# Three f32r products of high and low parts for q, k and v in the first stage, with x turned two tiles ahead

## The chip, the cores and the metric

The kernel runs on one core of a Trainium2 chip. The metric is the device time of one execution in microseconds (us). TensorE is called PE here, VectorE DVE, ScalarE ACT, GpSimd POOL and SyncE SP.

## What is computed

Two branches read the same layer-normalised input, and their product is added to the input. The first is attention over all 1024 positions with 16 heads of 16; the second is two layers of windowed attention and a gated feed-forward. Only the head of the first branch is touched by this change:

```python
x = L0_attn_x                      # (4, 1024, 256), f32
xn = _layernorm(x, axis=-1)
...
qkv = jnp.einsum('bld,ed->ble', x, w_qkv)   # x is xn here, w_qkv is 768 x 256
q, k, v = jnp.split(qkv, 3, axis=-1)
...
q = _rope(q)
k = _rope(k)
...
s = _L0_attn_ref(xn, L0_attn_w_qkv, L0_attn_w_out)
g = _silu(_L0_ffn_ref(xn, ...))
x = x + s * g
return x
```

The turned `xn` (features on the partitions) is also what the second branch starts from; the kernel keeps it in `xnt`.

## The kernel before

The program is four stages that follow one another: `prepare_tokens`, `global_attention`, `local_layers` and `combine`. Each is one block in which every engine has its own stream of instructions, in the order in which the code is written; only semaphores tie the streams together. The change lies in `prepare_tokens`, the first stage, and nothing else in it is reordered.

That stage goes over four batches `i`, each of eight tiles `t` of 128 tokens. A chunk `c` is four tiles. Three bodies are built: one for batch 0, one in a hardware loop for batches 1 and 2, and one for batch 3.

For each tile, PE's `project` makes q and k together (`ps_qk`, L296, 128 x 512) and v (`ps_v`, L299, 128 x 256), each from two halves `k` of the 256 features, in plain f32. The tokens' columns of `xs` are the stationary operand, the weights `wqkv` the moving one. DVE's `rotate` (L208 to L210) applies the rotary table to `ps_qk`; POOL adds the two parts into `qkr` (L162); PE's `turn_qk` transposes `qkr` into `ps_t` (L307), one tile late, behind the next tile's `project`. ACT copies v out (L263) and casts `ps_t` to the high half of `split` (L269); DVE's `low` (L216) subtracts that from `ps_t` for the low half. SP stores `split` and `v_sb` to DRAM after every chunk.

The next batch is prepared in between. SP loads its x. DVE's `normalise` (L183, L187) takes the statistics behind `rotate` and `low` of tiles 1 and 4; POOL's `inverse_deviation` (L141, L143) makes 1/deviation behind its sums of tiles 1 and 4; DVE's `scale` (L195) writes `xn` behind tiles 3 and 6. PE's `turn_x` (L285) transposes a chunk of `xn` into `ps_x` by eight transposes: chunk 1 of the running batch behind `project` of tile 2, chunk 0 of the next batch behind `project` of tile 7. ACT's `take_x` (L252) then copies `ps_x` to `xs`, behind its copy of v of that tile and ahead of its cast of that tile. POOL copies `xs` to `xnt` (L150, L154).

The first product of a chunk waits for `take_x`:

```python
if t % 4 == 0:
    pe.wait_ge(xs_done, 4 * i + 2 * c + 2)
if t >= 2 or not first:
    pe.wait_ge(rope_sin, 8 * i + t - 1)
    pe.wait_ge(v_copied, 8 * i + t - 1)
```

The weights of the second branch (`wt.wqkv`, `wt.w1`, each a high and a low f32r tensor) already have their place in SBUF in this stage and are loaded only in the next one.

Of the kernel before, what the change touches and what calls it, by code (L numbers as in the profile page):

```python
# [21 lines left out]
P = 128  # L22
# [5 lines left out]
CH = 512  # L28
# [13 lines left out]
def prepare_tokens(nc, wt, x, wqkv_t, rope, ident_in, xnt, qs_dram, ks_dram, v_dram, stored):  # L42

    with ExitStack() as ctx:
# [5 lines left out]
        wqkv = sb("a_wqkv", [P, KD, 3 * D])  # L50
        table = sb("a_rope", [P, TILES, 2, G_DIM])
# [6 lines left out]
        xs = sb("xs", [P, 2, KD, CH])  # L58
# [20 lines left out]
        x_turned = sem("x_turned")  # L79
        xs_done = sem("xs_done")  # L80
        xnt_done = sem("xnt_done")
        qk_mm = sem("qk_mm")
# [7 lines left out]
        low_done = sem("low_done")  # L90

        with nc.Block() as block:
# [39 lines left out]
            def _(pool):  # L132
# [12 lines left out]
                def body(i, last):  # L145
                    for c in range(2):
                        pool.wait_ge(xs_done, 4 * i + 2 * c + 2)
                        apart(pool, pool_passed)
                        for k in range(KD):
                            nc.gpsimd.tensor_copy(xnt[:, k, bass.ds(2 * i + c, 1), 1:].rearrange("p o n -> p (o n)"),  # L150
                                                  xs[:, c, k, :]).then_inc(xnt_done, 1)
                        if c == 0:

                            nc.gpsimd.tensor_copy(xnt[:, :, bass.ds(2 * i + 1, 1), 0:1].rearrange("p k o n -> p k (o n)"),  # L154
                                                  xs[:, 0, :, CH - 1:]).then_inc(xnt_done, 1)
                        for t in range(4 * c, 4 * c + 4):
                            pool.wait_ge(rope_sin, 8 * i + t + 1)
                            if t >= 2:
                                pool.wait_ge(qk_turned, 8 * i + t - 1)
                            elif not isinstance(i, int) or i:  # L160
                                pool.wait_ge(qk_turned, 8 * i + t - 1)
                            nc.gpsimd.tensor_tensor(qkr[:, t % 2, :], roped[:, t % 2, :], turned[:, t % 2, :],  # L162
                                                    ALU.add).then_inc(rope_sum, 1)
                            if not last and t in (1, 4):
                                inverse_deviation(i + 1, t // 4)
# [13 lines left out]
            def _(dve):  # L179
# [38 lines left out]

                def body(i, first, last):
                    for t in range(TILES):  # L220
                        rotate(i, t, first)
# [15 lines left out]
                dve.wait_ge(consts_in, 48)  # L237
                body(0, True, False)
# [5 lines left out]
            def _(act):  # L244
                def take_x(i, c, first):
                    if not first:

                        act.wait_ge(xnt_done, 5 * i + 2 * c - 2)
                        act.wait_ge(v_mm, 8 * i + 4 * c - 4)
                    act.wait_ge(x_turned, 2 * (2 * i + c) + 2)  # L250
                    for k in range(KD):
                        nc.scalar.copy(xs[:, c, k, :], ps_x[k][:, :]).then_inc(xs_done, 1)  # L252

                def body(i, first, last):
                    if first:
                        take_x(i, 0, True)
                    for t in range(TILES):
# [8 lines left out]
                        if t == TILES - 1 and not last:  # L266
# [4 lines left out]

                body(0, True, False)
# [5 lines left out]
            def _(pe):  # L278
                def turn_x(i, c, first):
                    pe.wait_ge(xn_done, 8 * i + 4 * c + 4)  # L280
                    if c or not first:
                        pe.wait_ge(xs_done, 4 * i + 2 * c)
# [5 lines left out]
                def project(i, t, first):  # L288
# [6 lines left out]
                    for k in range(KD):  # L295
                        mm = nc.tensor.matmul(ps_qk[t % 2][:, :], xs[:, c, k, s], wqkv[:, k, 0:2 * D], start=(k == 0), stop=(k == KD - 1))  # L296
                    mm.then_inc(qk_mm, 1)
                    for k in range(KD):
                        mm = nc.tensor.matmul(ps_v[t % 2][:, 0:D], xs[:, c, k, s], wqkv[:, k, 2 * D:], start=(k == 0), stop=(k == KD - 1))  # L299
# [10 lines left out]
                def body(i, first, last):  # L310
                    if first:
                        turn_x(i, 0, True)
                    for t in range(TILES):
# [3 lines left out]
                        if t == TILES - 1 and not last:  # L317
# [8 lines left out]
                pe.wait_ge(consts_in, 48)  # L326
                body(0, True, False)
# [1538 lines left out]
```

## Time and profile before

| | us |
|---|---|
| median of 3 runs | 2339.86 |
| lowest, highest | 2337.14, 2340.36 |
| the profiled execution | 2328.96 |
| its span, first to last instruction | 2327.2 |

Engines over the whole span: PE is busy 94% of it, DVE 70%, ACT 59%, POOL 26%. The mean granted TensorE clock is 0.971 of full speed. The first stage takes the first 139 us of the span, up to the last instruction of DVE in it, and SP's last stores are issued by 145 us.

The profile tells four things that are used below. A timeline lists the instructions of each engine in order of time, equal neighbours in one row, with the idle time ahead of a row and what ended it. A listing by line gives the number and the mean duration of a kind of instruction. A table of stretches gives each engine's busy time and the clock. A matmul's row lasts until its result is out, so that the distance between starts, not the duration, is the time that it takes of PE. A plain f32 matmul stands in the trace as two records.

### The profile page before, as it was taken

The numbers are of one execution on the slowest core, as the hardware profiler recorded it, in microseconds if no ns is written. First come the engines' busy times: TensorE is split into PE (matmuls) and PEld (weight loads), VectorE is DVE, ScalarE is ACT, GpSimd is POOL, SyncE is SP. The second block draws the span as 40 slices with busy tenths as digits, with TensorE's granted clock in tenths as the row PEclk, the third lists the DMA queues.
The fourth block names the chain that finished last, engine by engine and source line by source line (L and its number), as shares of the span: only waits on it lengthen the run. The fifth ranks groups of instructions, "written<-read, shape, count | busy, mean of one in ns | idle before, by whom it ended". The sixth has DMA issues, their size and how long they took to land. (4 is left out here: it accounts for less than half of the span.)

```text
span 2327.2 us, 43427 instructions
## 1 busy us (share of the span) xinstructions
PE 2195.7 (94%) x14592; PEld 1288.5 (55%) x14592; DVE 1621.7 (70%) x3789; ACT 1380.5 (59%) x2551; POOL 610.5 (26%) x490
## 2 busy tenths in 40 slices
PE   7869999999999979899999999899999999999976
PEld 4533333333333336566666666666666676676644
DVE  5768999999999936655666666556666656666534
ACT  2215888888888845555655555555555565565533
POOL 3521200000000024333332333332432333333201
PEclk9977999999999989999999999999999999999988
DMA  4585122211112022200000000000100000000303
GB/s 135 183 252 159 52 64 65 65 56 60 57 53 63 29 80 103 88 10 1 1 0 0 0 0 0 27 1 10 36 1 1 1 0 0 0 0 0 108 1 109
DMA packets 76984, 108.96 MB, mean 47 GB/s; under 512 B 14204, under 2 KB 49360, under 8 KB 76752
## 3 DMA queue, kind: packets, MB, share of 16 engines
q1 hardware_dynamic: 76864, 107.30, 14.4%
q8 instruction: 82, 1.34, 0.3%
q14 instruction: 38, 0.31, 0.0%
HBM read 68.74 MB, written 43.95 MB: 48 GB/s over the span
## 5 line engine op out<-in xcount | busy, mean ns | idle before, releaser
L669 DVE TENSOR_REDUCE maxima<-ps_m 128x1 f32<-128x512 f32 x1024 | 629.1, 683 | 20.7 <-PE ps_m L549 16.6
L737 ACT ACTIVATE probs<-ps_st 128x1024 f32<-128x1024 f32 x512 | 521.1, 1025 | 161.7 <-PE ps_st L576 142.6
L549 PE MATMUL ps_m<-k_st,q_st 48*128 48x512 f32 x1024 | 392.4, 466 | 19.9 <-DMA k_st<-ks 15.6
L1355 ACT ACTIVATE l_probs<-l_probs,l_neg_max 128x256 f32<-128x256 f32 x512 | 254.0, 498 | 194.5 <-DVE l_neg_max L1514 194.5
L576 PE MATMUL ps_st<-q_st,k_st 50*128 50x512 f32 x1024 | 367.5, 444 | 2.0 <-DMA q_st<-max_rows 1.6
L592 PE MATMUL ps_o<-probs,v_st 128*32 128x256 f32 x4096 | 322.1, 392 | 0.1
L1514 DVE CUSTOM_DVE_ANT_1 l_probs<-ring,l_mask 128x256 f32<-128x256 f32 x384 | 140.0, 421 | 198.5 <-PE ring L1123 198.0
L576 PEld LDWEIGHTS ps_st<-q_st,k_st 50*128 50x128 f32 x1024 | 154.5, 186 | 194.0 <-issue 173.8
L1334 ACT COPY p_turned<-ring 128x512 f32<-128x512 f32 x256 | 140.4, 599 | 163.7 <-PE ring L1083 163.6
L1042 POOL TENSOR_SCALAR clipped<-sumsq 128x16 f32<-128x16 f32 x64 | 16.2, 253 | 766.9 <-DVE sumsq L1481 766.9
L549 PEld LDWEIGHTS ps_m<-k_st,q_st 48*128 48x128 f32 x1024 | 166.7, 190 | 53.3 <-DVE maxima L669 31.5
L1044 POOL TENSOR_TENSOR inv_norm<-clipped,halves 128x16 f32<-128x16 f32 x64 | 187.6, 2931 | 5.3
L592 PEld LDWEIGHTS ps_o<-probs,v_st 128*32 128x32 f32 x4096 | 84.1, 108 | 169.5 <-ACT probs L737 110.4
L1573 DVE SCALAR_TENSOR_TENSOR hidden<-ffn,b_l,gate 128x512 f32<-128x512 f32 x96 | 71.9, 749 | 147.2 <-PE ffn L1137 72.3
L1137 PE MATMUL ffn<-hidden,w_l 128*128 128x512 f32 x384 | 172.6, 600 | 0.0
L1526 DVE TENSOR_SCALAR l_probs<-l_probs,l_inv_total 128x256 f32<-128x256 f32 x512 | 166.3, 388 | 4.5
L1046 POOL TENSOR_TENSOR rope_a<-rope_a,rope_b 128x1024 f32<-128x1024 f32 x64 | 157.0, 2453 | 0.0
L1083 PE MATMUL ring<-l_ident,l_probs 128*128 128x128 f32 x1024 | 142.2, 280 | 13.6 <-DVE l_probs L1526 13.6
L1095 PE MATMUL l_ps_o<-p_turned,v_ring 128*64 128x128 f32 x2048 | 149.5, 284 | 5.3 <-ACT p_turned L1334 5.3
L1137 PE MATMUL ffn<-f_high,w_high 128*128 128x512 f32 x352 | 148.1, 421 | 5.7 <-DVE f_low L1564 5.6
L1095 PEld LDWEIGHTS l_ps_o<-p_turned,v_ring 128*64 128x64 f32 x2048 | 110.2, 138 | 66.0 <-issue 53.3
L508 POOL TENSOR_TENSOR max_hl<-row_max,zeros 128x16 fp32r<-128x16 f32 x32 | 7.1, 222 | 531.8 <-DVE row_max L678 531.8
(156 smaller groups left out, 3864.7 us busy)
## 6 DMA issues: line engine op xcount, KB each, us to landing
qs<-split SPq DMA_DIRECT2D x16, 512.0 KB, 3.5
ks<-split SPq DMA_DIRECT2D x16, 512.0 KB, 5.1
q_st<-qs SPq DMA_DIRECT2D x64, 128.0 KB, 2.5
k_st<-ks SPq DMA_DIRECT2D x64, 128.0 KB, 3.1
o<-o_sb SPq DMA_DIRECT2D x32, 256.0 KB, 2.3
hidden<-o SPq DMA_DIRECT2D x17, 256.0 KB, 6.6
x_in<-in_L_attn_x_dram SPq DMA_DIRECT2D x8, 512.0 KB, 5.6
v<-v_sb SPq DMA_DIRECT2D x16, 256.0 KB, 4.7
```

What stands on the lines that cost most here:

```text
L549: nc.tensor.matmul(bank(base, use)[:, :], q_st[u][r, qt * P:(qt + 1) * P], k_st[u][r, h * CH:(h + 1) * CH], start=True, stop=True).then_in ...
L576: mm = nc.tensor.matmul(ps_st[j][:, h * CH:(h + 1) * CH], k_st[u][r, kt * P:(kt + 1) * P], q_st[u][r, h * CH:(h + 1) * CH], start=True, st ...
L592: mm = nc.tensor.matmul(ps_o[r:r + 32, q], v_st[:, kt, 2 * u + j, :], probs[:, kt % 4, j, h * CH + q.start:h * CH + q.stop], start=(kt == ...
L669: nc.vector.tensor_reduce(maxima[:, par, side(e), tile + e // 4, e % 2:e % 2 + 1], bank(base, k + e)[:, :], AX_X, ALU.max).then_inc(m_used, 1)
L737: nc.scalar.activation(probs[:, kt % 4, j, :], ps_st[j][:, :], ACT.Exp, scale=float(G_DIM) ** -0.5).then_inc(exp_done, 1)
L1044: nc.gpsimd.tensor_tensor(inv_norm[:, :], clipped[:, :], halves[:, :], ALU.pow).then_inc(inv_done, 1)
L1046: nc.gpsimd.tensor_tensor(rope_a[:, :, :], rope_a[:, :, :], rope_b[:, :, :], ALU.add).then_inc(added, 1)
L1083: mm = nc.tensor.transpose(ring[(PT + p) % 2][:, (2 * j + s) * P:(2 * j + s + 1) * P], probs[:, 2 * p + j, s * P:(s + 1) * P], wt.ident[:, :])
L1095: mm = nc.tensor.matmul(ps_o[j * HDIM:(j + 1) * HDIM, p * P:(p + 1) * P], v_ring[:, slot, head * HDIM:(head + 1) * HDIM], p_turned[:, p % ...
L1137: mm = nc.tensor.matmul(ffn[bank][:, :], a, b, start=(n == 0), stop=(n == len(operands) - 1))
L1355: nc.scalar.activation(probs[:, head, :], probs[:, head, :], ACT.Exp, bias=neg_max[:, head:head + 1], scale=-1.0, accum_out=total[:, head: ...
L1526: ins = nc.vector.tensor_scalar(probs[:, head, :], probs[:, head, :], inv_total[:, head:head + 1], None, ALU.mult)
```

## The change

`project` takes three f32r products for each half of the features in place of one f32 product: high x with high weights, high x with low weights, low x with high weights. The parts of the weights are made once, at the start: ACT casts `wqkv` into `wt.wqkv[0]`, DVE subtracts that from `wqkv` into `wt.wqkv[1]`. PE now waits for them ahead of its first `turn_x`. The parts of x are made for every chunk: `take_x` makes four copies of `ps_x` in place of two, the f32 one straight into `xnt` and a cast into `xs_high`, and DVE's new `x_low` subtracts the one from the other into memory that belongs to `wt.w1[0]`. POOL's copies to `xnt` go away but for the edge column.

`turn_x` and `take_x` for the next batch move from tile 7 to tile 6. Chunk 1 of the running batch is still turned behind tile 2. `x_low` stands at the head of tiles 3 and 7 on DVE, ahead of their `rotate`. `xs_done`, for which the first product of a chunk waits, now counts `x_low`.

```diff
+        w_parts = [w[:, :, 0:3 * D] for w in wt.wqkv]
...
-        xs = sb("xs", [P, 2, KD, CH])
+        xs = [sb("xs_high", [P, 2, KD, CH], F32R), wt.w1[0][:, :, 0:2 * CH].rearrange("p k (c n) -> p c k n", c=2)]
...
+        TERMS3 = [(k, a, b) for k in range(KD) for a, b in ((0, 0), (0, 1), (1, 0))]
...
                     for c in range(2):
-                        pool.wait_ge(xs_done, 4 * i + 2 * c + 2)
-                        apart(pool, pool_passed)
-                        for k in range(KD):
-                            nc.gpsimd.tensor_copy(xnt[:, k, bass.ds(2 * i + c, 1), 1:].rearrange("p o n -> p (o n)"),
-                                                  xs[:, c, k, :]).then_inc(xnt_done, 1)
...
+                def x_low(i, c):
+                    for k in range(KD):
+                        dve.wait_ge(xs_high, 4 * i + 2 * c + k + 1)
+                        src = xnt[:, k, bass.ds(2 * i + c, 1), 1:].rearrange("p o n -> p (o n)")
+                        nc.vector.tensor_tensor(xs[1][:, c, k, :], src, xs[0][:, c, k, :], ALU.subtract).then_inc(xs_done, 1)
+
                 def body(i, first, last):
+                    if first:
+                        x_low(i, 0)
                     for t in range(TILES):
+                        if t == 3:
+                            x_low(i, 1)
+                        if t == TILES - 1 and not last:
+                            x_low(i + 1, 0)
                         rotate(i, t, first)
...
                 dve.wait_ge(consts_in, 48)
+                for k in range(KD):
+                    dve.wait_ge(w_high, k + 1)
+                    nc.vector.tensor_tensor(w_parts[1][:, k, :], wqkv[:, k, :], w_parts[0][:, k, :], ALU.subtract).then_inc(w_low, 1)
...
                 def take_x(i, c, first):
                     if not first:
 
-                        act.wait_ge(xnt_done, 5 * i + 2 * c - 2)
                         act.wait_ge(v_mm, 8 * i + 4 * c - 4)
                     act.wait_ge(x_turned, 2 * (2 * i + c) + 2)
                     for k in range(KD):
-                        nc.scalar.copy(xs[:, c, k, :], ps_x[k][:, :]).then_inc(xs_done, 1)
+                        nc.scalar.copy(xnt[:, k, bass.ds(2 * i + c, 1), 1:].rearrange("p o n -> p (o n)"), ps_x[k][:, :]).then_inc(xnt_done, 1)
+                        nc.scalar.copy(xs[0][:, c, k, :], ps_x[k][:, :]).then_inc(xs_high, 1)
...
+                act.wait_ge(consts_in, 48)
+                for k in range(KD):
+                    nc.scalar.copy(w_parts[0][:, k, :], wqkv[:, k, :]).then_inc(w_high, 1)
...
-                    for k in range(KD):
-                        mm = nc.tensor.matmul(ps_qk[t % 2][:, :], xs[:, c, k, s], wqkv[:, k, 0:2 * D], start=(k == 0), stop=(k == KD - 1))
+                    for n, (k, a, b) in enumerate(TERMS3):
+                        mm = nc.tensor.matmul(ps_qk[t % 2][:, :], xs[a][:, c, k, s], w_parts[b][:, k, 0:2 * D], start=(n == 0), stop=(n == len(TERMS3) - 1))
                     mm.then_inc(qk_mm, 1)
...
-                        if t == TILES - 1 and not last:
+                        if t == TILES - 2 and not last:
                             turn_x(i + 1, 0, False)
...
                 pe.wait_ge(consts_in, 48)
+                pe.wait_ge(w_low, KD)
```

v is changed in the same way as q and k (L299), and ACT's `take_x` for the next batch goes from `TILES - 1` to `TILES - 2` as PE's `turn_x` does.

How the streams stand. On DVE, batch 0 from tile 1's statistics to tile 3's `scale`, before: `stats` and `moments` are `normalise`, `roped` and the two `turned` are `rotate`, `split` is `low`, `xn` is `scale`.

```order
L187 BN_AGGR moments<-stats 128x2 x4
L208 TENSOR_TENSOR roped<-ps_qk,a_rope 128x512
L209 TENSOR_TENSOR turned<-ps_qk,a_rope 128x32x8
L210 TENSOR_TENSOR turned<-ps_qk,a_rope 128x32x8
L216 TENSOR_TENSOR split<-ps_t,split 128x4x128
L208 TENSOR_TENSOR roped<-ps_qk,a_rope 128x512
L209 TENSOR_TENSOR turned<-ps_qk,a_rope 128x32x8
L210 TENSOR_TENSOR turned<-ps_qk,a_rope 128x32x8
L216 TENSOR_TENSOR split<-ps_t,split 128x4x128
L195 TENSOR_SCALAR xn<-x_in,moments,rstd 128x256 x4
```

The same place on DVE now (`w_high` is the memory of `wt.w1[0]`, which holds low x):

```order
L192 BN_AGGR moments<-stats 128x2 x4
L213 TENSOR_TENSOR roped<-ps_qk,a_rope 128x512
L214 TENSOR_TENSOR turned<-ps_qk,a_rope 128x32x8
L215 TENSOR_TENSOR turned<-ps_qk,a_rope 128x32x8
L221 TENSOR_TENSOR split<-ps_t,split 128x4x128
L228 TENSOR_TENSOR w_high<-xnt,xs_high 128x512 x2
L213 TENSOR_TENSOR roped<-ps_qk,a_rope 128x512
L214 TENSOR_TENSOR turned<-ps_qk,a_rope 128x32x8
L215 TENSOR_TENSOR turned<-ps_qk,a_rope 128x32x8
L221 TENSOR_TENSOR split<-ps_t,split 128x4x128
L200 TENSOR_SCALAR xn<-x_in,moments,rstd 128x256 x4
```

Two subtractions stand between `low` of tile 1 and `rotate` of tile 3, and whatever they wait for keeps that `rotate` and all behind it.

On ACT, the end of batch 0 before, from the copy of v of tile 6 on:

```order
L263 COPY v_sb<-ps_v 128x256
L269 CAST split<-ps_t 128x4x128
L263 COPY v_sb<-ps_v 128x256
L252 COPY xs<-ps_x 128x512 x2
L269 CAST split<-ps_t 128x4x128
```

And now:

```order
L283 COPY v_sb<-ps_v 128x256
L271 COPY xnt<-ps_x 128x512
L272 CAST xs_high<-ps_x 128x512
L271 COPY xnt<-ps_x 128x512
L272 CAST xs_high<-ps_x 128x512
L289 CAST split<-ps_t 128x4x128
L283 COPY v_sb<-ps_v 128x256
L289 CAST split<-ps_t 128x4x128
```

The copies of x, now four, stand ahead of the cast of tile 6 instead of tile 7's.

## Rows read from the trace of the kernel before

**Rows 1.** Table of stretches: us, each engine's busy us, clock, DMA share, GB/s

```profile
100.00:120.00 20.00, 17.43 (x79) 11.35 (x78) 13.13 (x32) 5.28 (x12) 9.27 (x11) 1.00 0.57 207
```

**Rows 2.** Timeline, PE alone, two tiles of batch 2: start us, us, engine, line, instruction

```profile
86.81 1.88 PE L296 MATMUL ps_qk<-a_wqkv,xs 128*128 128x512 f32 x4
88.53 1.03 PE L299 MATMUL ps_v<-a_wqkv,xs 128*128 128x256 f32 x4
89.40 1.04 PE L285 MATMUL ps_x<-a_ident,xn 128*128 128x128 f32 x8
90.27 0.60 PE L307 MATMUL ps_t<-a_ident,qkr 128*128 128x128 f32 x4
90.71 1.88 PE L296 MATMUL ps_qk<-a_wqkv,xs 128*128 128x512 f32 x4
```

**Rows 3.** Timeline, first product of batches 0, 2 and 3, and DVE's last instruction

```profile
15.72 3.78 PE L296 MATMUL ps_qk<-a_wqkv,xs 128*128 128x512 f32 x4 [1.16 <-ACT xs L252]
...
79.01 3.45 PE L296 MATMUL ps_qk<-a_wqkv,xs 128*128 128x512 f32 x4 [2.12 <-ACT xs L252]
...
110.13 1.98 PE L296 MATMUL ps_qk<-a_wqkv,xs 128*128 128x512 f32 x4 [1.93 <-ACT xs L252]
...
138.23 0.69 DVE L216 TENSOR_TENSOR split<-ps_t,split 128x512 fp32r<-128x512 f32 x1 [1.46 <-ACT split L269]
```

**Rows 4.** Timeline, the start of the stage

```profile
12.61 1.94 PE L285 MATMUL ps_x<-a_ident,xn 128*128 128x128 f32 x8 [12.61 <-DVE xn L195]
12.79 1.52 DVE L195 TENSOR_SCALAR xn<-x_in,moments,rstd 128x256 f32<-128x256 f32 x4 [0.32 <-POOL rstd L143]
```

**Rows 5.** Timeline, f32r products of the third stage, at full and at low clock

```profile
1510.38 0.63 PE L1070 MATMUL ps_q<-wqkv_high,h_high 128*128 128x512 f32 x1
1510.81 0.63 PE L1070 MATMUL ps_q<-wqkv_low,h_high 128*128 128x512 f32 x1
...
1527.66 0.40 PE L1070 MATMUL ps_v<-wqkv_high,h_low 128*128 128x512 f32 x1
1527.90 0.39 PE L1070 MATMUL ps_v<-wqkv_high,h_high 128*128 128x512 f32 x1
```

**Rows 6.** Groups by line and shape, DVE: xcount, busy us, mean ns, idle before

```profile
L1564 DVE TENSOR_TENSOR f_low<-hidden,f_high 128x512 fp32r<-128x512 f32 x32 | 20.5, 681 | 0.0
```

**Rows 7.** Timeline, DVE beside POOL: `scale` twice, and two products of the last stage

```profile
95.15 1.96 DVE L195 TENSOR_SCALAR xn<-x_in,moments,rstd 128x256 f32<-128x256 f32 x4
95.27 1.37 POOL L150 COPY xnt<-xs 128x512 f32 x2
...
105.58 1.37 DVE L195 TENSOR_SCALAR xn<-x_in,moments,rstd 128x256 f32<-128x256 f32 x4
...
2312.74 1.27 POOL L1734 TENSOR_TENSOR gated<-s_late,silu 128x512 f32<-128x512 f32 x1 [0.17 <-ACT silu L1725]
2313.25 1.30 DVE L1743 TENSOR_TENSOR gated<-wqkv_low,silu 128x512 f32<-128x512 f32 x1
```

**Rows 8.** Timeline, the second half of batch 2 on DVE, POOL and ACT

```profile
98.89 1.39 DVE L183 BATCH_NORM_STATS2 stats<-x_in 128x6 f32<-128x256 f32 x4
...
100.74 0.66 DVE L208 TENSOR_TENSOR roped<-ps_qk,a_rope 128x512 f32<-128x512 f32 x1
...
102.57 0.68 DVE L208 TENSOR_TENSOR roped<-ps_qk,a_rope 128x512 f32<-128x512 f32 x1
...
103.99 1.27 POOL L162 TENSOR_TENSOR qkr<-roped,turned 128x512 f32<-128x512 f32 x1 [0.39 <-DVE turned L210]
...
108.24 0.59 ACT L269 CAST split<-ps_t 128x512 fp32r<-128x512 f32 x1 [3.03 <-PE ps_t L307]
...
108.72 0.38 ACT L263 COPY v_sb<-ps_v 128x256 f32<-128x256 f32 x1
...
108.99 1.09 ACT L252 COPY xs<-ps_x 128x512 f32<-128x512 f32 x2
```

**Rows 9.** Table of stretches, the start of the second stage, columns as in rows 1

```profile
160.00:170.00 10.00, 10.00 (x18) 4.75 (x17) 10.00 (x18) 0.00 (x0) 0.86 (x4) 0.50 0.91 262
```

More of the change, by code:

```diff
@@ L79, in prepare_tokens @@
         x_turned = sem("x_turned")
+        w_high, w_low = sem("a_w_high"), sem("a_w_low")
+        xs_high = sem("xs_high")
         xs_done = sem("xs_done")
         xnt_done = sem("xnt_done")
+        edge_done = sem("edge_done")
         qk_mm = sem("qk_mm")
@@ L146, in body @@
                     for c in range(2):
-                        pool.wait_ge(xs_done, 4 * i + 2 * c + 2)
-                        apart(pool, pool_passed)
-                        for k in range(KD):
-                            nc.gpsimd.tensor_copy(xnt[:, k, bass.ds(2 * i + c, 1), 1:].rearrange("p o n -> p (o n)"),
-                                                  xs[:, c, k, :]).then_inc(xnt_done, 1)
                         if c == 0:
+                            pool.wait_ge(xnt_done, 4 * i + 2)
+                            apart(pool, pool_passed)
                             nc.gpsimd.tensor_copy(xnt[:, :, bass.ds(2 * i + 1, 1), 0:1].rearrange("p k o n -> p k (o n)"),
-                                                  xs[:, 0, :, CH - 1:]).then_inc(xnt_done, 1)
+                                                  xnt[:, :, bass.ds(2 * i, 1), CH:].rearrange("p k o n -> p k (o n)")).then_inc(edge_done, 1)
                         for t in range(4 * c, 4 * c + 4):
@@ L281, in turn_x @@
                     if c or not first:
-                        pe.wait_ge(xs_done, 4 * i + 2 * c)
+                        pe.wait_ge(xs_high, 4 * i + 2 * c)
                     for k in range(KD):
@@ L294, in project @@
                         pe.wait_ge(v_copied, 8 * i + t - 1)
-                    for k in range(KD):
-                        mm = nc.tensor.matmul(ps_qk[t % 2][:, :], xs[:, c, k, s], wqkv[:, k, 0:2 * D], start=(k == 0), stop=(k == KD - 1))
+                    for n, (k, a, b) in enumerate(TERMS3):
+                        mm = nc.tensor.matmul(ps_qk[t % 2][:, :], xs[a][:, c, k, s], w_parts[b][:, k, 0:2 * D], start=(n == 0), stop=(n == len(TERMS3) - 1))
                     mm.then_inc(qk_mm, 1)
-                    for k in range(KD):
-                        mm = nc.tensor.matmul(ps_v[t % 2][:, 0:D], xs[:, c, k, s], wqkv[:, k, 2 * D:], start=(k == 0), stop=(k == KD - 1))
+                    for n, (k, a, b) in enumerate(TERMS3):
+                        mm = nc.tensor.matmul(ps_v[t % 2][:, 0:D], xs[a][:, c, k, s], w_parts[b][:, k, 2 * D:], start=(n == 0), stop=(n == len(TERMS3) - 1))
                     mm.then_inc(v_mm, 1)
@@ L316, in body @@
                             turn_x(i, 1, first)
-                        if t == TILES - 1 and not last:
+                        if t == TILES - 2 and not last:
                             turn_x(i + 1, 0, False)
```

## The prediction

> **What bounds the kernel now.** I read the table of stretches first, then the timelines of the first stage. In a plain stretch of that stage PE is busy 17.4 of 20 us and every other engine less [rows 1], and PE's rows follow one another without a gap: a tile's q, k and v start at 86.81 and the transposes behind them at 89.40, 2.59 later; eight transposes of x take 0.87 and a tile's four 0.44 [rows 2]. So a tile costs PE 3.03 us, and a batch of eight with 16 transposes of x some 26.0. The first products of batches 0, 2 and 3 start at 15.72, 79.01 and 110.13 [rows 3], so that two batches took 63.29 and the next 31.12. What is missing between 26.0 and 31.1 is seen in the same rows: the first product of a batch waits some 2 us for ACT's copy of x, and then runs at the low clock in batch 2, 3.45 for what takes 1.88 otherwise [rows 2, 3]. DVE ends the stage at 138.92 [rows 3]. All that follows hangs on that end, so what the stage loses or gains moves the whole kernel.
>
> **The change, part by part.**
>
> Products. An f32r product of 512 columns starts 0.24 after the one before it at full clock, and 0.43 at the low one [rows 5]. I take 0.235: six for q and k cost 1.41, where f32 takes 1.72 (86.81 to 88.53) [rows 2]. No row shows an f32r product of 256 columns. Plain f32 at 256 takes half of what it takes at 512 (0.87 against 1.72) [rows 2], so I take half, 0.12, and 0.72 for six; as dear as 512 columns it would be 0.24 and 1.41. A gain beyond half has no row. So a tile's products cost 2.13 in place of 2.59.
>
> The start. PE now waits for the parts of the weights. ACT's casts need only the constants, which were there at 12.61, when PE began [rows 4]; ACT is idle then, so two casts are over before DVE is free. DVE ends its second `scale` at 12.79 + 1.52 = 14.31 [rows 4]. A subtraction of 512 columns takes 0.68 [rows 6]; two of 768 take, in proportion, 1.9, to 16.2. Then eight transposes at the low clock, 1.94 [rows 4], to 18.15; four copies of `ps_x` at 0.48 apart, the last 0.60, 2.04 (two take 1.09, and the cast is as long) [rows 8], to 20.2; the last subtraction, 0.7. The first product starts at about 20.95 in place of 15.72: **5.2 lost**. At the ends, casts that come late would add 1, and subtractions that hide behind `scale` would save 1.
>
> A batch now. PE alone would need 8 x (2.13 + 0.44) + 1.74 = 22.3. DVE needs 8 rotations with their low parts at 1.83 (100.74 to 102.57), two statistics at 1.85 (98.89 to 100.74) [rows 8], two `scale` at 1.3 to 1.9 [rows 7] and four new subtractions at 0.61 to 0.68: 23.7. Neither sets the pace alone, since both wait in turn. I follow the chain from the start of a batch's first product:
> - `rotate` of the last tile starts only when DVE is through with the subtractions. POOL's sum starts 1.42 behind it (102.57 to 103.99) and takes 1.27 [rows 8]. So PE's transposes of that tile start at 2.65, where PE was ready at 2.13. Then 0.49 + 2.13 + 0.44 + 2.13 + 0.87: the transposes of tile 1 start at **8.7**.
> - ACT gets them 0.63 later, casts (0.48 to the next), copies v (0.27) and makes its four copies, 2.04 [rows 8], to 12.1. The last subtraction adds 0.7 and some waiting: the fifth product starts at **12.95**. PE was ready near 11.7, so it waits over 1 us there, where it did not wait before.
> - DVE held `rotate` of tile 3 behind these subtractions. From 12.85 it has no more gaps: rotation and low part 1.85, `scale`, rotation and low part 1.85, statistics 1.85. `scale` here starts while POOL still sums tile 3. Beside POOL's copies it took 1.96 in place of 1.37 [rows 7], so I take 1.9. That is 20.3; with 1.42 + 1.27 the transposes of tile 5 start at **23.05**.
> - Again ACT: cast, v and four copies, to 26.5. DVE takes the low part of tile 5 (24.3 to 24.9), `scale` (to 26.2) and the two subtractions (to 27.5). The next batch starts at **27.55**, 1.3 after PE is ready.
>
> So a batch takes 27.6 in place of 31.1. POOL loses its two copies per chunk (1.37 for two [rows 7]), which lie beside other work: nothing but the cover for DVE changes. No DMA is added. SP waits for the same events, which come earlier, and behind its waits stand only its own stores and loads.
>
> The sum. The first product at 20.95. Batch 0 takes 27.6 and 1.3 more, as its first product and part of the second run at 0.43 for 512 columns [rows 5]; its end is 49.85. Two batches more: 105.05. The last one has no statistics and no `scale`: fifth product at 12.9, the eighth 8.3 later at 21.2, its q and k 1.6 later, then 1.42 + 1.27 and 2.0 for transposes, cast and low part: 27.5. The stage ends at 132.6 in place of 138.92, **6.3 earlier**. Nothing behind it is changed, so the profiled execution would take 2328.96 - 6.3 = 2322.7. That execution is 10.9 shorter than the median of the runs; set against the median, 2339.86 - 6.3 = **2333.6**.
>
> **A rule that speaks against it.** On the last stage's rows, POOL's two-operand product runs from 2312.74 to 2314.01, and DVE's product of two SBUF operands, started at 2313.25, ends only at 2314.55, 1.30 for what takes 0.68 elsewhere [rows 6, 7]. The Trainium skill, SBUF — State Buffer, "Who interferes with whom", says that a VectorE instruction with two SBUF inputs and a GpSimd instruction that reads SBUF exclude each other, the second one waiting for all of the first; the trace agrees. The new subtractions are of that kind and POOL's sums read SBUF, so they meet. In the chain above the first subtraction at tile 3 does meet a sum, at no cost, because the second one waits for ACT; the pair at tile 7 comes after the sum of tile 6 has ended (24.9).
>
> **The rivals.**
> - *The subtractions block on the path.* If one per chunk is held by a POOL sum, 1.30 - 0.68 = 0.62 for each of the seven chunks after the first is 4.3: 2337.9. For it: rows 7; against it: the times just given.
> - *`scale` is not held.* Then 0.6 less in three batches, 1.8: 2331.8. For it: POOL's sum is another instruction than the copies of rows 7.
> - *The clock falls at the new waits.* Before, it fell after a wait of 2.12 with only transposes ahead of it, and not after 1.93 [rows 3]; the waits are now 1.3 and over 1, with products in between. If each of three batches starts at the low clock, that costs 1.3 each, as in batch 0: 2337.5.
> - *A 256-column f32r product is as dear as a 512-column one.* A tile costs 0.69 more. The transposes of tile 1 come 1.55 later in each middle batch, some 2.2 in the first, and the last one, which PE then sets, loses 3.3: 8.6 in all, 2342.2.
> - *The clock stays low (slower than before).* In the second stage PE was busy all the time and yet at 0.50 of the clock [rows 9]. At the low clock a tile's products take 6 x 0.43 + 6 x 0.215 = 3.87 and its transposes 0.9, so a batch would take 42, 14.4 more. One such batch gives 2348. It decides from 0.44 of a batch on, some 18 us at the low clock. Against it: this stage's rows at full clock, with PE as busy.
> - That the change does not do what it says is part of the forecast: the wait for x at a batch's start goes from 2.1 to 1.3 only, and a wait at the fifth product is new.
>
> **How the numbers follow.** Forecast 0.48, with a range of its own from 2331 to 2336; blocked subtractions 0.14; `scale` not held 0.10; clock falls 0.11; dear 256 columns 0.08; low clock 0.09. A difference of 0.2%, 4.7 us, is about what a measurement of this kernel can tell from none: faster means below 2335.2. The forecast lies there in five sixths of its chance, 0.40, and `scale` not held adds 0.10: 0.50. Slower by 0.2% is the low clock, 0.09. The rest, 0.41, is the same. The range reaches down to 2328.5 (a start that loses 4.2 and batches 1 us shorter) and up over the dear products to 2342.5; the low clock is left out.
>
> **What would show it.** In the profile after: the first product at about 21; twelve products of a tile in 2.1; first products of batches 27.6 apart; the fifth product of a batch waiting over 1 us for DVE; the stage's end near 132.6. Wrong would be a 256-column product well off 0.12, subtractions well above 0.7, or 0.43 between the starts of f32r products of 512 columns and a lower clock in the table of stretches after the first two tiles.

## The result, and the profile after

The changed kernel takes 2326.66 us (median of 16 runs, 2320.78 to 2335.74), the kernel before 2337.4 beside it (16 runs, 2326.1 to 2340.36). The ratio is 0.9968, 95% interval 0.9953 to 0.9982: 7.5 us faster by the ratio, between 4.2 and 11.0; the two medians lie 10.7 apart. The profiled execution takes 2324.15, its span is 2322.1, 5.1 shorter than before. The sixteen executions of the changed kernel spread over 15 us, the longer ones at a lower mean granted clock (2320.78 at 0.973, 2335.74 at 0.965), so a profile shows one of them and not the median.

The timeline of the changed kernel, first stage, with the first products of the batches (20.97, 49.81, 77.69, 105.39), three of the fifth products, one wait between them and the last instruction of DVE; it answers to [rows 3, 4]:

```profile
14.24 1.81 DVE L257 TENSOR_TENSOR wqkv_low<-a_wqkv,wqkv_high 128x768 fp32r<-128x768 f32 x2
16.16 1.94 PE L308 MATMUL ps_x<-a_ident,xn 128*128 128x128 f32 x8 [16.16 <-DVE wqkv_low L257]
...
20.97 0.79 PE L319 MATMUL ps_qk<-wqkv_high,xs_high 128*128 128x512 f32 x1 [2.87 <-DVE w_high L228]
...
34.84 0.50 PE L319 MATMUL ps_qk<-wqkv_high,xs_high 128*128 128x512 f32 x1 [0.49 <-DVE w_high L228]
...
49.81 0.48 PE L319 MATMUL ps_qk<-wqkv_high,xs_high 128*128 128x512 f32 x1 [1.56 <-DVE w_high L228]
...
61.56 0.66 PE L330 MATMUL ps_t<-a_ident,qkr 128*128 128x128 f32 x4 [0.53 <-POOL qkr L167]
...
62.71 0.50 PE L319 MATMUL ps_qk<-wqkv_high,xs_high 128*128 128x512 f32 x1 [0.50 <-DVE w_high L228]
...
77.69 0.47 PE L319 MATMUL ps_qk<-wqkv_high,xs_high 128*128 128x512 f32 x1 [1.55 <-DVE w_high L228]
...
105.39 0.50 PE L319 MATMUL ps_qk<-wqkv_high,xs_high 128*128 128x512 f32 x1 [1.36 <-DVE w_high L228]
...
118.26 0.50 PE L319 MATMUL ps_qk<-wqkv_high,xs_high 128*128 128x512 f32 x1 [1.10 <-DVE w_high L228]
...
132.10 0.69 DVE L221 TENSOR_TENSOR split<-ps_t,split 128x512 fp32r<-128x512 f32 x1 [1.60 <-ACT split L289]
```

(The trace calls the low part of x `w_high`, after the tile whose memory it borrows.) The first product comes 5.25 later than before; the batches are 28.84, 27.88, 27.70 and 27.40 long, and the stage ends at 132.79 in place of 138.92, 6.13 earlier.

The table of stretches of the changed kernel, columns as in [rows 1]: the clock is 1.00 in both stretches, and from 60 on DVE is as busy as PE. (For the stage's first products their pace tells more than that column: in tile 0 those of 512 columns start 0.43 apart, 22.41 to 22.84, which is the pace at the low clock in [rows 5].)

```profile
20.00:60.00 40.00, 34.81 (x202) 29.93 (x203) 31.93 (x80) 13.18 (x31) 16.54 (x18) 1.00 0.38 133
60.00:120.00 60.00, 50.47 (x309) 42.80 (x308) 51.56 (x120) 23.98 (x54) 26.51 (x27) 1.00 0.61 210
```

DVE of the changed kernel, timeline: the low parts of x and `scale`, each beside a POOL sum (first two rows; POOL's sums start at 88.11 and 91.88) and free of one (the other rows); it answers to [rows 7]:

```profile
88.89 1.66 DVE L228 TENSOR_TENSOR w_high<-xnt,xs_high 128x512 fp32r<-128x512 f32 x2 [0.46 <-ACT xs_high L272]
...
92.33 1.97 DVE L200 TENSOR_SCALAR xn<-x_in,moments,rstd 128x256 f32<-128x256 f32 x4
...
102.76 1.38 DVE L200 TENSOR_SCALAR xn<-x_in,moments,rstd 128x256 f32<-128x256 f32 x4
104.05 1.28 DVE L228 TENSOR_TENSOR w_high<-xnt,xs_high 128x512 fp32r<-128x512 f32 x2
...
116.53 0.69 DVE L228 TENSOR_TENSOR w_high<-xnt,xs_high 128x512 fp32r<-128x512 f32 x1 [0.56 <-ACT xs_high L272]
117.51 0.69 DVE L228 TENSOR_TENSOR w_high<-xnt,xs_high 128x512 fp32r<-128x512 f32 x1 [0.29 <-ACT xs_high L272]
```

The last two rows are the pair at tile 3 of batch 3. No sum runs beside it (POOL's last one ended at 115.36), yet it takes 1.67 from 116.53 to 118.20, as long as the 1.66 beside a sum: its second subtraction waits for ACT's second cast.

In these two executions not all of the 6.13 reaches the end. In the second stage ACT takes the exponentials of one score tile after another, 2.16 apart at half clock and 1.23 at full. Timeline of ACT, the kernel before, around the return of the clock, and the 33rd score tile:

```profile
195.76 1.02 ACT L737 ACTIVATE probs<-ps_st 128x1024 f32<-128x1024 f32 x1 [1.14 <-PE ps_st L576]
197.92 1.02 ACT L737 ACTIVATE probs<-ps_st 128x1024 f32<-128x1024 f32 x1 [1.14 <-PE ps_st L576]
199.60 1.03 ACT L737 ACTIVATE probs<-ps_st 128x1024 f32<-128x1024 f32 x1 [0.66 <-PE ps_st L576]
...
231.45 1.03 ACT L737 ACTIVATE probs<-ps_st 128x1024 f32<-128x1024 f32 x1 [0.21 <-PE ps_st L576]
```

The same of the changed kernel:

```profile
182.56 1.94 ACT L761 ACTIVATE probs<-ps_st 128x1024 f32<-128x1024 f32 x2 [50.49 <-PE ps_st L600]
...
194.68 1.02 ACT L761 ACTIVATE probs<-ps_st 128x1024 f32<-128x1024 f32 x1 [1.14 <-PE ps_st L600]
196.35 1.03 ACT L761 ACTIVATE probs<-ps_st 128x1024 f32<-128x1024 f32 x1 [0.64 <-PE ps_st L600]
197.58 1.03 ACT L761 ACTIVATE probs<-ps_st 128x1024 f32<-128x1024 f32 x1 [0.21 <-PE ps_st L600]
...
226.97 1.03 ACT L761 ACTIVATE probs<-ps_st 128x1024 f32<-128x1024 f32 x1 [0.21 <-PE ps_st L600]
```

The clock returns 11.6 behind the first score tile before (187.96 to 199.60) and 13.8 behind it after. So one more tile is slow, and the lead is 5.40 at the first score tile and 4.48 at the 33rd. From there to the end of the span both take the same, 2095.7 and 2095.1.

### The profile page after: what moved, and what is told of

It reads as the page before. It is cut to its first block and busy times, and to the rows that moved or that the text cites. A ratio compares the mean times of both kernels' runs of the same rounds, so it can differ in the third digit from the quotient of the medians.

```text
span 2322.1 us, 43709 instructions
## 1 busy us (share of the span) xinstructions
PE 2179.7 (94%) x14720; PEld 1298.9 (56%) x14720; DVE 1634.6 (70%) x3807; ACT 1389.7 (60%) x2569; POOL 601.1 (26%) x474
## 5 line engine op out<-in xcount | busy, mean ns | idle before, releaser
L573 PEld LDWEIGHTS ps_m<-k_st,q_st 48*128 48x128 f32 x1024 | 167.0, 191 | 53.3 <-DVE maxima L693 31.4
```

The lines of the kernel that those rows point to most:

```text
L573: nc.tensor.matmul(bank(base, use)[:, :], q_st[u][r, qt * P:(qt + 1) * P], k_st[u][r, h * CH:(h + 1) * CH], start=True, stop=True).then_in ...
```

## The experiments

All profiled executions together. "Stage end" is DVE's last instruction of the first stage, "slow" the time from the first score tile to the first that comes faster than 2.16, "rest" the span behind the 33rd. In the expectations "pairs of score tiles" are these score tiles (two score products of 512 columns and one exponential).

| kernel | first product | stage end | first score tile | slow | 33rd | rest | ratio to before (95%) |
|---|---|---|---|---|---|---|---|
| before | 15.72 | 138.92 | 187.96 | 11.6 | 231.45 | 2095.7 | |
| changed | 20.97 | 132.79 | 182.56 | 13.8 | 226.97 | 2095.1 | 0.9968 (0.9953, 0.9982) |
| e1 early turn | 15.86 | 124.85 | 173.51 | 20.2 | 220.70 | 2096.1 | 0.9954 (0.9935, 0.9973) |
| e2 products alone | 21.01 | 147.26 | 196.26 | 33.6 | 248.95 | 2093.6 | 1.0036 (1.0019, 1.0052) |
| e3 start free | 17.58 | 130.05 | 178.32 | 9.4 | 220.81 | 2094.3 | 0.9941 (0.9919, 0.9963) |
| e5 low from PSUM | 20.12 | 128.63 | 178.46 | 31.4 | 230.21 | 2095.1 | 0.9949 (0.9930, 0.9969) |
| e7 in gaps | 17.49 | 124.90 | 173.57 | 36.2 | 227.24 | 2095.4 | 0.9932 (0.9909, 0.9955) |
| e8 plain first | 15.76 | 126.07 | 174.73 | 36.2 | 228.38 | 2095.3 | 0.9945 (0.9923, 0.9967) |
| e9 gaps filled | 17.46 | 125.43 | 191.57 | 0 | 231.72 | 2095.1 | 0.9991 (0.9978, 1.0003) |

**e1, the early turn alone.** Edit to the kernel before, on ACT and on PE:

```diff
-                        if t == TILES - 1 and not last:
+                        if t == TILES - 2 and not last:
```

> The kernel before with one thing of the change alone: PE turns the next batch's first chunk of x, and ACT copies it, one tile earlier (behind tile 6, not tile 7); the products stay plain f32, POOL keeps its copies. Theory (the gain comes from the early turn, because the batch start of before lost a wait of 2.1 us and then ran its first product at the low clock): no wait and no low clock at the three batch starts, batches of about 27 to 27.5 us in place of 31.1, first product still at 15.7, stage end near 129, some 10 us earlier than before (138.9) and some 3.7 earlier than in the changed kernel (132.8). Rival (the shorter f32r products bring the gain, the early turn little): stage end between 137 and 139, at most 2 us faster than before.

The stage ends at 124.85, 14.07 before the kernel before and 7.94 before the changed one. PE in its timeline, with the first products of batches 1 and 2, and the stretch 40 to 120:

```profile
43.37 1.88 PE L296 MATMUL ps_qk<-a_wqkv,xs 128*128 128x512 f32 x4
...
69.33 0.60 PE L307 MATMUL ps_t<-a_ident,qkr 128*128 128x128 f32 x4
69.77 1.88 PE L296 MATMUL ps_qk<-a_wqkv,xs 128*128 128x512 f32 x4
```

```profile
40.00:120.00 80.00, 79.44 (x338) 51.10 (x337) 62.46 (x150) 27.47 (x62) 44.03 (x48) 1.00 0.67 232
```

No wait and no low clock at a batch's start; PE is busy 79.44 of 80 us and a batch takes 26.40. The theory held and was too small: I had allowed 27 to 27.5 for a batch.

**e2, the products alone.** The same two lines of the changed kernel back to `TILES - 1`; `x_low(i + 1, 0)` stands at the end of tile 7.

> The changed kernel with the turn of x and ACT's copies put back behind tile 7 (the low part of x for the next batch moves behind them); the f32r products, the parts of the weights and ACT's copies stay. Theory: the first product of a batch waits again for the whole chain of transposes, ACT's four copies and DVE's low parts, longer than before since the chain has more in it; batches of about 30 us, stage end near 140, some 7 us later than in the changed kernel and 1 later than before. Rival (the products bring the gain): stage end within 1 us of the changed kernel's 132.8.

The stage ends at 147.26, later than even the theory said. Waits and low clock at the batch's start are back and longer, in the timeline of PE:

```profile
52.73 0.76 PE L319 MATMUL ps_qk<-wqkv_high,xs_high 128*128 128x512 f32 x1 [3.83 <-DVE w_high L228]
53.29 0.63 PE L319 MATMUL ps_qk<-wqkv_low,xs_high 128*128 128x512 f32 x1
...
86.03 0.76 PE L319 MATMUL ps_qk<-wqkv_high,xs_high 128*128 128x512 f32 x1 [3.94 <-DVE w_high L228]
```

With e1 this makes a square of stage ends:

| | turn behind tile 7 | behind tile 6 |
|---|---|---|
| plain f32 products | 138.92 | 124.85 |
| f32r products | 147.26 | 132.79 |

The early turn gains 14.1 or 14.5, the products with all that they need cost 8.3 or 7.9. The two hardly touch each other, and the change's 6.13 is their difference. Of the 7.9, the first product's delay is 5.1 (20.97 for 15.86) and the batches are the other 2.8.

**e3, the start.** PE's wait for the weights' low part moved:

```diff
+                    if t == 0 and first:
+                        pe.wait_ge(w_low, KD)
...
                 pe.wait_ge(consts_in, 48)
-                pe.wait_ge(w_low, KD)
```

> The changed kernel, but PE's wait for the low part of the weights stands ahead of the first product, not ahead of the first transposes of x. Theory (the start loses 5.2 us because casts, weight parts, transposes, x copies and low parts run one after the other, and the weight parts can lie beside the transposes): transposes at 12.6 again, first product near 17.4 in place of 20.97, all later events 3.5 earlier, stage end near 129.3. Rival (the first product then waits for DVE's or ACT's queue anyway, or the time is given back in batch 0): stage end within 1 us of 132.8.

```profile
12.69 1.94 PE L308 MATMUL ps_x<-a_ident,xn 128*128 128x128 f32 x8 [12.69 <-DVE xn L200]
17.58 0.77 PE L321 MATMUL ps_qk<-wqkv_high,xs_high 128*128 128x512 f32 x1 [2.96 <-DVE w_high L228]
...
47.10 0.47 PE L321 MATMUL ps_qk<-wqkv_high,xs_high 128*128 128x512 f32 x1 [1.56 <-DVE w_high L228]
```

(PE's timeline of this kernel.) The first product comes 3.39 earlier, as the theory said; batch 0 takes 29.52 in place of 28.84, so that 2.74 is left at the stage's end. The rows show where batch 0 gives 0.7 back: tile 1 still begins at the low clock here (the product with low weights at 21.99 takes 0.63), and in the changed kernel the same product, at 25.19, takes 0.39.

**e4, the low part of x from PSUM.** ACT casts both halves, then DVE subtracts, then ACT copies to `xnt`:

```diff
-                        nc.vector.tensor_tensor(xs[1][:, c, k, :], src, xs[0][:, c, k, :], ALU.subtract).then_inc(xs_done, 1)
+                        nc.vector.tensor_tensor(xs[1][:, c, k, :], ps_x[k][:, :], xs[0][:, c, k, :], ALU.subtract).then_inc(xs_done, 1)
```

> The changed kernel, but ACT casts both halves of a chunk first, DVE takes the low part from PSUM in place of the copy in SBUF (so one of its operands is no longer in SBUF), and ACT copies to xnt after that. Theory (the batch's pace is set by the chain of ACT's four copies, the subtractions held by POOL's sum, and DVE behind them): the subtractions take about 0.65 each beside POOL's sums too, the fifth product comes some 0.5 to 0.75 earlier, a batch is some 0.7 shorter and the stage ends 2 to 2.5 earlier, near 130.5. Rival (neither the order of the copies nor the held subtraction is on the path): stage end within 0.7 of 132.8.

The stage ended at 128.56, yet the kernel took 2383.95 us, ratio 1.0200 (1.0172 to 1.0227). Most of the loss lies between 300 and 800 us, in the second stage, where nothing was edited. Page (instructions loaded), timelines of DVE and PE, and table of stretches of this kernel:

```profile
q14 instruction: 64, 0.52, 0.1%
```

```profile
355.29 1.29 DVE L694 TENSOR_REDUCE maxima<-ps_m 128x1 f32<-128x512 f32 x2 [2.64 <-issue]
...
356.04 0.79 PE L574 MATMUL ps_m<-k_st,q_st 48*128 48x512 f32 x1 [2.03 <-DVE maxima L694]
```

```profile
360.00:380.00 20.00, 20.00 (x112) 6.71 (x112) 12.78 (x22) 10.21 (x10) 0.45 (x2) 0.51 0.04 14
```

DVE stops for 2.64 us with nothing to wait for ("issue"), PE then waits 2.03 for it, and behind that PE runs at half clock for 20 us or more. This comes back about every 100 us. The changed kernel has 39 packets of code on that queue in place of 64, and none of these stops. The edit had made DVE's program four instructions shorter (`ps_x` needs no address worked out in the loop). In the listing of DVE's program, its loop of the second stage, 276 instructions long, begins at instruction 384 in the kernel before, 406 in the changed one and 402 here. The Trainium skill, Runtime: NRT & Kernel Launch, "Instruction fetch mechanics", says that an engine other than PE holds two blocks of 256 instructions, fetched in order, and that a taken branch to a block that is not held has to wait for a fetch. By that a loop of 276 fits in two blocks from most places and needs three from 19 of 256, an estimate from that page. Where the blocks begin shows in no trace: counted from the listing's own start none of these places would need three, so only their distances bear on it. Two runs put it to the test.

**e5, the same with DVE's loop back at 406**, by four small memsets behind the first stage:

```diff
+                for n in range(4):
+                    nc.vector.memset(stats[:, n // 24, (n // 6) % 4, n % 6:n % 6 + 1], 0.0)
```

> The previous kernel (low parts from PSUM) with four tiny memsets of DVE behind the first stage, which compute nothing that is used; DVE is idle there. They make up for the four address instructions that the edit had taken out of DVE's program, so that DVE's loop of the second stage again begins at the same place of its program as in the changed kernel. Theory (the 50 us were lost in the second stage because DVE's loop lay so that its code was loaded anew in every pass; PE then waited 2 us and its clock fell): stage end near 128.6 as in that kernel, no stretch of the second stage at half clock after its start, 64 code packets back to some 39, time about 4 us below the changed kernel, near 2321. Rival (the new order of ACT's copies itself disturbs the later stage): again about 2380.

39 packets, and the table of stretches at the same place is at full clock:

```profile
360.00:380.00 20.00, 19.92 (x193) 8.07 (x193) 19.48 (x34) 16.62 (x17) 0.44 (x2) 1.00 0.28 81
```

The time is 2322.11. Now the edit itself can be read: the pairs of subtractions take 1.28 each time (1.65 to 1.81 at tile 3 of the changed kernel), the fifth product no longer waits in batches 0 to 2, and the stage ends 4.16 earlier than in the changed kernel, where I expected 2 to 2.5 at first. Two things changed at once, the order of ACT's copies and the place of the operand. By the rows of batch 3 the order matters even with no sum beside the pair: there the wait for the second cast alone makes 1.67 of it. The two were not tried apart.

**e6, the kernel before with ten such memsets**, so that the loop begins at 394.

> The kernel before with ten tiny memsets of DVE behind the first stage and nothing else; DVE is idle there for some 11 us. DVE's loop of the second stage then begins 10 instructions later in its program: before had it at 384, the changed kernel at 406, the slow kernel at 402, this one at 394. Theory (a loop of 276 instructions whose place is wrong has its code loaded in each pass): the second stage gets stretches at half clock and the kernel loses 40 to 60 us, with nothing changed in the first stage (end at 138.9). Rival (the place of the code doesn't matter): within 0.2% of before.

2368.76 us, ratio 1.0155 (1.0130 to 1.0180), 63 packets for 38, the first stage's end within 1 us of before. DVE's timeline and the stretch 300 to 800, where before has a clock of 1.00:

```profile
365.94 2.49 DVE L671 TENSOR_REDUCE maxima<-ps_m 128x1 f32<-128x512 f32 x4 [2.41 <-issue]
```

```profile
300.00:800.00 500.00, 490.40 (x4475) 192.98 (x4475) 461.53 (x788) 390.65 (x394) 23.15 (x92) 0.96 0.20 57
```

So the place of the code alone costs 36 us (1.55% of 2334), a little under the range that I gave. That the stops are loads of code is read from the packets and not seen in an instruction. The two slow places, 394 and 402, lie between the fast ones, 384 and 406; one stretch of 19 slow places, as in the estimate above, would fit. The change moved this loop by 22 instructions, past the places 394 and 402.

**e7, the edits of e3 and e5 and a new order on DVE at tile 6**: `scale`, low part of tile 5, low parts of the next x.

> The changed kernel with three edits together: PE waits for the weights' low part ahead of the first product only; low parts of x from PSUM, with the xnt copies behind them (and the four memsets); and DVE's order at tile 6: `scale` ahead of the low part of tile 5, where DVE waited 1.1 us for ACT, then the low parts of x for the next batch. Theory (DVE with its waits sets the batch): first product near 17, the wait at a batch's start nearly gone, batches of about 26 us, stage end 122 to 123, 10 earlier than the changed kernel. Rival (DVE has no time left, so that a new order brings nothing beyond the previous kernel's 26.9): stage end near 125.5.

DVE's timeline and the stretch 40 to 120:

```profile
67.35 2.35 DVE L200 TENSOR_SCALAR xn<-x_in,moments,rstd 128x256 f32<-128x256 f32 x4
69.63 0.68 DVE L221 TENSOR_TENSOR split<-ps_t,split 128x512 fp32r<-128x512 f32 x1
70.23 1.27 DVE L227 TENSOR_TENSOR w_high<-ps_x,xs_high 128x512 fp32r<-128x512 f32 x2
```

```profile
40.00:120.00 80.00, 70.95 (x437) 60.97 (x436) 72.13 (x163) 33.86 (x74) 37.84 (x37) 1.00 0.66 229
```

The first product comes at 17.49, the batches are 26.80 and 26.61: the rival was nearer. DVE has no gap left at tile 6, and `scale`, moved under POOL's work, takes 2.35 in place of 1.38; 1.37 of the wait at a batch's start stays. The stage ends at 124.90, no earlier than in e1, which keeps plain products.

**e8, plain products for the first four tiles** on top of e7, from `xnt` and `wqkv`.

> The same, and the first four tiles of batch 0 use plain f32 products of the copied x and the weights as loaded, so that the first product waits for no part of anything; their casts and low parts are left out. Theory (the start's loss is only the wait for parts): first product near 15.8 as in the kernel before, stage end 1 to 1.5 earlier than in the previous kernel, near 121.5. Rival (plain products at the low clock give that back): the same stage end as the previous kernel within 0.5.

The first product comes at 15.76, but the stage ends 1.17 later than in e7: the plain products of those tiles take it back, the first one at the low clock (3.78 for what takes 1.88 later). The rival was nearer.

**e9, e10, e11 and e12: where the gain goes in the second stage.** In its profile e7 ends the first stage 7.9 ahead of the changed kernel and is 0.3 behind it at the 33rd score tile. Its slow stretch is 36.2 long, 22.4 more, and (1 - 1.23 / 2.16) = 0.43 of that is 9.6. e9 fills PE's waits with f32r products that nobody uses, from the end of the first stage on (32 and 32, one and a half behind each of 48 maxima products, 8 and 10):

```diff
+                        fill(CH)
+                        fill(CH // 2)
```

> The kernel with the edits in the gaps (e7), and TensorE fills its waits between the first stage's last product and the second stage's first pair of score tiles with f32r products that nobody uses: 32 behind the first stage, 32 ahead of the second, one of 512 and one of 256 columns behind each of the 48 first maxima products (0.35 us beside their 0.25, where DVE needs 0.68 for each), and 8 and 10 in the two later waits. Theory (the gain at the stage's end is taken back because the clock is low until well into the second stage: in e7 the pairs of score tiles came 2.16 us apart for 36 us, 1.23 apart behind that): the clock stays at full speed, no pair 2.16 apart, 36 x (1 - 1.23 / 2.16) = 15.5 less than e7, a span near 2307. Rival (the clock falls all the same): then a maxima product with its two fills takes 1.26 in place of 0.68, 28 us more than e7, near 2350.

Table of stretches and ACT's timeline of e9:

```profile
140.00:160.00 20.00, 20.00 (x62) 9.90 (x62) 14.94 (x23) 0.00 (x0) 1.95 (x8) 1.00 1.17 284
160.00:180.00 20.00, 20.00 (x66) 10.35 (x64) 13.40 (x21) 0.00 (x0) 0.44 (x2) 1.00 0.52 158
```

```profile
196.17 1.02 ACT L781 ACTIVATE probs<-ps_st 128x1024 f32<-128x1024 f32 x1 [0.76 <-PE ps_st L611]
197.40 1.03 ACT L781 ACTIVATE probs<-ps_st 128x1024 f32<-128x1024 f32 x1 [0.21 <-PE ps_st L611]
```

The clock stayed up and no score tile was slow: 40.15 from the first to the 33rd, where e7 takes 53.67. But the fills made a maxima product 0.97 long where DVE needs 0.60, and the first score tile came 18.0 later. The theory of the clock held, the price of the fills was wrong, and the span is 2326.8.

Is the slow stretch a matter of chance? Two programs were profiled once more.

> The changed kernel once more, nothing edited, for a second profile of the same program. Theory (how long the clock stays low in the second stage differs between executions, not between kernels): the first stage ends at 132.8 again within 0.3, but the last pair of score tiles 2.16 us apart comes at another time than 196, anywhere from 9 to 38 us behind the first pair, and the span differs by 0.43 of that. Rival (it belongs to the kernel): 13.8 us behind the first pair again, within 1.

> The kernel with the edits in the gaps (e7) once more, nothing edited. Theory (the low stretch differs between executions): first stage ends at 124.9 again within 0.3, the low stretch is not 36 us but shorter, and the span is shorter by 0.43 of the difference, down to 2311 if it is 9 us. Rival (it belongs to the kernel): 36 us again, span 2322 to 2323.

The changed kernel: stage end 132.97, 18.0 slow in place of 13.8, span 2323.0. The gaps kernel: stage end 124.86, 36.2 slow again, span 2324.9. For e7 the rival held; for the changed kernel it missed (13.8 within 1). Two profiles of each kernel do not settle it, and the times of the executions without a profile speak for chance. e7's six lie between 2312.78, at a mean clock of 0.973, and 2324.95, at 0.967, and both of its profiles are of long ones (2324.61 and 2326.95). By these clocks the time at the low clock differs by some 28 us, and 0.43 of that is 12, an estimate that comes to the 12.2 by which the two times differ. So the slow stretch of 36.2 need not belong to e7, but no trace of a short execution shows it. What ends the slow stretch after 9.4 in one profile and after 36.2 in another stays open.

e12 has one fill behind every second maxima product, and 3 in place of 10.

> As e9, but with fewer fills in the second stage's lead: one product of 512 columns behind every second maxima product, and 3 in place of 10 in the last wait. In e9 the clock held, but a maxima product with its two fills took 0.97 where DVE needs 0.60, and the first pair of score tiles came 18.0 later than in e7; two maxima products (0.33 and 0.40 apart by e9's and later rows) and one fill of 0.43 with its change of weights are 1.16 for what DVE needs 1.20. Theory (the clock takes the gain back, and the fills' length was e9's cost): clock 1.00 to the first pair, the first pair at 173 to 175 as in e7 (173.57), pairs 1.23 apart from there on, span 2307 to 2309, some 15 below e7 and the changed kernel. Rival (PE with fewer fills falls back to the low clock): then 24 fills at 0.43 stand in its way, the first pair comes at about 180, and the span is 2325 or more.

```profile
142.97 0.75 PE L582 MATMUL ps_m<-k_st,q_st 48*128 48x512 f32 x1 [0.92 <-DVE maxima L713]
```

```profile
150.00:155.00 5.00, 5.00 (x10) 2.17 (x9) 3.25 (x6) 0.00 (x0) 0.00 (x0) 0.50 1.49 366
```

(PE's timeline and table of stretches of e12.) PE waited 0.92 for DVE, which was still at its memsets of `k_st`; the clock fell, and each pair of maxima products with its fill took 1.87. The rival held: first score tile at 189.46, 2330.0 us, ratio 0.9997 (0.9980 to 1.0013). A filling that costs nothing was not found.

By their ratios to before e3 and e7 are the fastest, 0.27% and 0.36% below the changed kernel. The intervals overlap or touch that of the changed kernel (0.9953 to 0.9982), so that they beat the kernel before, but are not shown to beat the changed one.

## Why the prediction was right, and where it was not

- *Products.* 0.235 and 0.12 between starts were right: 0.23 and 0.12 in the trace below. The transposes ahead of an f32r product take 0.35 (58.33 to 58.68) in place of 0.44, which I had not seen coming.
- *The start.* 20.95 predicted, 20.97 measured, by the steps named: the transposes of x at 16.16 for 16.2. e3 shows that 3.39 of the 5.25 hangs on one wait that PE need not make so early; I had taken its place as given.
- *A batch.* 28.9, 27.6, 27.6 and 27.5 predicted; 28.84, 27.88, 27.70 and 27.40 measured. The chain over DVE, POOL and ACT was right inside the batch, too: in batch 1 the fifth product comes 12.90 behind the first (12.95 predicted) and the transposes of tile 5 23.13 (23.05). The step that was off is PE's wait: "the fifth product waits over 1 us" is 0.49 to 0.50 in three batches. In batch 1 PE had stood 0.53 before it, at the transposes of tile 2 (61.56), because POOL began that tile's sum only at 60.22, behind its 1/deviation; the prediction left this wait out. Together the two are 1.03, and in batch 3, which has no 1/deviation, the fifth product waits 1.10. The wait at the batch's start is 1.36 to 1.56 for 1.3.
- *The subtractions beside POOL.* "At no cost" was right in batches 1 and 2, for the reason given: the pair at tile 3 takes 1.65 and 1.66, and 1.67 in batch 3 with no sum beside it. In batch 0 it takes 1.81, 0.14 more. The Trainium skill, SBUF — State Buffer, "Who interferes with whom", says that a VectorE instruction with two SBUF inputs contends with a GpSimd instruction that reads SBUF, and one with at most one such input, outside the two-port modes, does not; e5, with one operand in PSUM, takes 1.28 (59.01 to 60.29) while POOL's sum runs from 58.77 to 60.05, in agreement.
- *`scale` beside the sum*: 1.97 for the predicted 1.9, 1.38 for 1.3.
- *The clock in the first stage* did not fall at waits of up to 1.56.
- *What made the gain.* The prediction took 0.46 a tile for the products into one sum with the early turn and never asked what either gives alone. e1 and e2 do: the turn 14, the products -8. PE at plain f32 can make a batch in 26.40 once x is there, and is then the bound (79.44 of 80 us). With the parts of x the chain over DVE, ACT and POOL takes 27.7 to 27.9. So the cheaper products took work off PE and gave the others more than PE had saved.
- *"What the stage loses or gains moves the whole kernel."* In the two profiles 6.13 at the stage's end are 4.48 at the 33rd score tile and 5.1 in the span, and the profile of e7 keeps nothing of its lead of 7.9 over the changed kernel. Over all executions the sentence holds as far as the intervals tell. By the ratios the changed kernel gains 7.5 for 6.1 at the stage's end, e1 10.7 for 14.1, e3 13.8 for 8.9, e5 11.9 for 10.3, e7 15.9 for 14.0 and e8 12.8 for 12.9, and e2 loses 8.4 for 8.3; in each case the stage's figure lies in the interval of the ratio. Behind the 33rd tile the rest of the span is alike within 4.3 us in all kernels of the table, e10, e11 and e12 (2093.5 to 2097.8), so in these profiles what is lost or gained behind the first stage is lost or gained ahead of that tile, in the slow stretch for the most part.

The net of 6.3 lies in the measured interval of 4.2 to 11.0. The predicted time of 2333.6 is 6.9 above the measured median: 2.5 because it was set against a median of three runs that was that much above the one of sixteen, and 4.4 because the medians differ by 10.7 and not by 6.3. The measured median lies 1.8 below the stated range, which began at 2328.5; the ratio, set against 2339.86, gives 2332.4, inside it. The medians lie further apart than the ratio says because of how the executions fall: before, ten of sixteen took over 2336 and six under 2331.1. That is chance, and the prediction had no part in it.

Products of the changed kernel, timeline of PE, for the first point:

```profile
51.05 0.39 PE L319 MATMUL ps_qk<-wqkv_high,w_high 128*128 128x512 f32 x1
51.28 0.28 PE L322 MATMUL ps_v<-wqkv_high,xs_high 128*128 128x256 f32 x1
51.40 0.28 PE L322 MATMUL ps_v<-wqkv_low,xs_high 128*128 128x256 f32 x1
```

## What to carry to other kernels

Take a change of two ideas apart before it is priced: ask of each what the stage would do with that one alone, and which engine is the bound then. Count the instructions that an edit adds to or takes from each engine's program ahead of a hardware loop, since the loop's place can cost more than the edit brings. And follow a gain to the end of the kernel over many executions: the profile of e7 is 4.6 shorter than that of the kernel before, and its ratio over six executions says 15.9.

## What was not expected of the hardware

- A loop of 276 DVE instructions lost 36 us (e6), or some 59 (e4: ratios 1.0200 and 0.9949 with and without), from two of four places in its program, with stops of 2.1 to 2.6 us and 25 more packets of code.
- PE was busy 20.00 of 20 us at a clock of 0.50 (e7, 180 to 200 us), so being busy did not by itself bring the clock back in that stretch. The Trainium skill, TensorE: Matmul & The Clock Gate, "Part 1: The HAM clock gate (the "warmup" mystery)", says that activity releases the throttle; e9 agrees (busy 20.00 of 20 us at 1.00, twice, from 140 to 180 us), and this stretch does not. The stretch in e7's profile:

```profile
180.00:200.00 20.00, 20.00 (x115) 6.51 (x111) 12.06 (x21) 9.44 (x10) 5.35 (x4) 0.50 0.62 216
```

- A wait of 0.92 was followed by a fall of the clock in e12, and waits of 1.56 in the first stage were not.
